# Softmax's second half moved, attention's x tiles loaded as f32 and cast on VectorE, U and W_O loaded in pieces

## What was changed

In the expert stage the softmax's second half goes from after the third branch product to after the sixth (in the last tile it stays), and the transposes of its result from after the seventh pair of branch matmuls to after the eighth. The spread matmuls and the products P stand ahead of the next tile's projection in each slot, and most of them one slot later counted from their own number, two in slot 1 and none in slot 7.

In the attention pass x is loaded as f32 by SyncE's queue into three buffers that lie over AhF, AhI, AvF and AvI, which are written only later; VectorE casts each tile to bf16 (`a_cast`), and ScalarE squares the f32 tile. SyncE loads gamma and temperature first, then x0, wqkv, x1 and x2, then the small tensors and the other x tiles. GpSimd loads U and W_O in four pieces each, one for each x tile that has landed; W_Q is loaded once wqkv is no longer needed, since nothing else lies in its place.

```diff
+SPREAD_AT = [(0,), (1, 2), (3,), (4,), (5,), (6,), (7,), ()]
@@ _vorder
         for k in range(NCH):
+            if s >= 1:
+                order += [(s - 1, "wr", w) for w in SPREAD_AT[k]]
             if s + 1 < NT:
                 order.append((s + 1, "proj", k))
-            if s >= 1:
-                order.append((s - 1, "wr", k))
@@ buffers
+    xf = [AhF.bitcast(F32), AhI.bitcast(F32), AvFI.bitcast(F32)]
+    x16 = [at(f"x16_{i}", [128, NCH * TILE], BF16, (48 + 8 * i) * KB) for i in range(3)]
@@ tensor_program
             b0 = 2 * (t % 2)
-            e.wait_ge(S[f"x_in{t % 4}"], 16 * (t // 4 + 1))
+            e.wait_ge(S["a_cast"], t + 1)
...
-        e.wait_ge(S["ld_U"], 16)
-        e.wait_ge(S["ld_WOT"], 16)
+        e.wait_ge(S["ld_U"], 64)
+        e.wait_ge(S["ld_WOT"], 64)
...
-                if more:
-                    proj(s + 1, jc)
                 if s >= 1:
                     if jc == 0:
                         e.wait_ge(S["wfm"], s)
-                    spread(s - 1, jc)
+                    for k in SPREAD_AT[jc]:
+                        spread(s - 1, k)
+                if more:
+                    proj(s + 1, jc)
...
-                if kc == (3 if last else 6):
+                if kc == (3 if last else 7):
                     weights_by_expert(s)
@@ vector_program
+        def a_cast(t):
+            e.wait_ge(S[f"x_in{t % 3}"], 16 * (t // 3 + 1))
+            if t >= 3:
+                e.wait_ge(S["a_qkv"], 3 * (t - 2))
+            e.tensor_copy(x16[t % 3], xf[t % 3]).then_inc(S["a_cast"], 1)
+
+        a_cast(0)
...
+        a_cast(1)
         a_var(0)
         for t in range(NT):
+            if t + 2 < NT:
+                a_cast(t + 2)
             if t + 1 < NT:
                 a_var(t + 1)
             a_qkv(t)
...
             for k in range(NCH):
+                if s >= 1:
+                    for w in SPREAD_AT[k]:
+                        weighted(s - 1, w)
                 if more:
                     residual(s + 1, k)
-                if s >= 1:
-                    weighted(s - 1, k)
...
-                if kc == 2:
+                if kc == (2 if last else 5):
                     softmax_back(s)
@@ scalar_program
-            e.activation(xsq, x16[t % 4], AF.Square).then_inc(S["a_sq"], 1)
+            e.activation(xsq, xf[t % 3], AF.Square).then_inc(S["a_sq"], 1)
@@ sync_program
+        def x_load(t):
+            if t >= 3:
+                e.wait_ge(S["a_cast"], t - 2)
+                e.wait_ge(S["a_sq"], t - 2)
+            e.dma_start(out=xf[t % 3], in_=dx[t * 128:(t + 1) * 128, :]).then_inc(S[f"x_in{t % 3}"], 16)
+
+        e.dma_start(out=gammaS, in_=dw["gamma"]).then_inc(S["ld_gamma"], 16)
+        e.dma_start(out=tempS, in_=dw["temp"]).then_inc(S["ld_temp"], 16)
+        x_load(0)
+        e.dma_start(out=wqf, in_=dw["wqkvT"]).then_inc(S["ld_wqkv"], 16)
+        x_load(1)
+        x_load(2)
...
+        for t in range(3, NT):
+            x_load(t)
@@ gpsimd_program
-        for t in range(4):
-            x_load(t)
-            if t == 0:
-                load(identb, "ident", "ld_identb")
-        for t in range(4, NT):
-            x_load(t)
-        load(Ub, "U", "ld_U")
-        load(WOTb, "WOT", "ld_WOT")
+        load(identb, "ident", "ld_identb")
+        for t in range(NT):
+            e.wait_ge(S[f"x_in{t % 3}"], 16 * (t // 3 + 1))
+            dst, name = ((Ub, "U"), (WOTb, "WOT"))[t // 4]
+            piece = slice(t % 4 * 2048, (t % 4 + 1) * 2048)
+            e.dma_start(out=dst[:, piece], in_=dw[name][:, piece]).then_inc(S["ld_" + name], 16)
         load(bTb, "bT", "ld_bT")
         load(R1Tb, "R1T", "ld_R1T")
+        e.wait_ge(S["wq_c"], NCH)
+        load(WQb, "WQ", "ld_WQ")
         e.wait_ge(S["a_qkv"], 3 * NT)
-        e.wait_ge(S["a_sq"], NT)
         load(woutb, "woutT", "ld_wout")
-        e.wait_ge(S["a_gram"], NT)
-        e.wait_ge(S["a_nsq"], 2 * NT)
-        load(WQb, "WQ", "ld_WQ")
```

More of the change, by code:

```diff
@@ L148, in build_program @@
     AhI = sb("AhI", [128, NCH * D], BF16)
-    AvF = sb("AvF", [128, NCH * KR], BF16)
-    AvI = sb("AvI", [128, NCH * KR], BF16)
+    AvFI = sb("AvFI", [128, 2 * NCH * KR], BF16)
+    AvF, AvI = AvFI[:, 0:NCH * KR], AvFI[:, NCH * KR:2 * NCH * KR]
     R1Tb = nc.alloc_sbuf_tensor("R1Tb", [128, NCH * D], BF16)
@@ L219, in build_program @@
     Cb = at("Cb", [128, NCH * KR], BF16, 48 * KB)
[L221 to L228, removed]
+    xf = [AhF.bitcast(F32), AhI.bitcast(F32), AvFI.bitcast(F32)]
+    x16 = [at(f"x16_{i}", [128, NCH * TILE], BF16, (48 + 8 * i) * KB) for i in range(3)]
+    xsq = at("xsq", [128, NCH * TILE], BF16, 72 * KB)
+    wqf = at("wqf", [128, NCH * 384], F32, 32 * KB)
+    wqc = at("wqc", [128, NCH * 384], BF16, 80 * KB)
+    qk = [at(f"qk{i}", [128, 2 * TILE], BF16, (86 + 2 * i) * KB) for i in range(2)]
+    trs = [at(f"trs{i}", [128, 1024], BF16, (90 + 2 * i) * KB) for i in range(2)]
+    nsqj = at("nsqj", [128, TILE], BF16, 94 * KB)
+    ssb = [ssb0, at("ssb1", [128, TILE], F32, 95 * KB)]
     woutb = at("woutb", [128, D], BF16, 48 * KB)
@@ L256, in build_program @@
         "ld_U", "ld_WOT", "ld_WQ", "ld_R1T", "ld_WINT", "ld_Vf", "ld_Vix", "ld_WIN", "ld_Wiy",
-        "ld_WK", "ld_Wf", "x_in0", "x_in1", "x_in2", "x_in3", "y_in0", "y_in1", "y_in2", "out_st",
+        "ld_WK", "ld_Wf", "x_in0", "x_in1", "x_in2", "a_cast", "y_in0", "y_in1", "y_in2", "out_st",
         "consts", "wq_g", "wq_mean", "wq_c", "a_negm", "a_msq", "a_sq", "a_m2", "a_var", "a_ln", "a_s",
@@ L276, in a_stats @@
             b0 = 2 * (t % 2)
-            e.wait_ge(S[f"x_in{t % 4}"], 16 * (t // 4 + 1))
+            e.wait_ge(S["a_cast"], t + 1)
             if t >= 2:
                 e.wait_ge(S["a_var"], t - 1)
-            column_sums(b0, negid, x16[t % 4], S["a_negm"])
+            column_sums(b0, negid, x16[t % 3], S["a_negm"])
             e.wait_ge(S["a_sq"], t + 1)
@@ L290, in a_qkv @@
                     i = e.matmul(bank[4 + g % 2], wqc[:, c * 384 + oc * 128:c * 384 + (oc + 1) * 128],
-                                 rch(x16[t % 4], c), start=(c == 0), stop=(c == NCH - 1))
+                                 rch(x16[t % 3], c), start=(c == 0), stop=(c == NCH - 1))
                 i.then_inc(S["a_qkv"], 1)
@@ L913, in sync_program @@
     def sync_program(e):
-        for dst, name in ((wqf, "wqkvT"), (gammaS, "gamma"), (tempS, "temp"), (identf, "ident"),
-                          (alphaS, "alpha"), (alpha16, "alpha16"), (r1bS, "r1b"),
+        def x_load(t):
[9 more added lines that the diff above has]
+        x_load(2)
+        for dst, name in ((identf, "ident"), (alphaS, "alpha"), (alpha16, "alpha16"), (r1bS, "r1b"),
                           (r2bS, "r2b"), (ebS, "eb"), (nvinvS, "nvinv"), (selS, "sel")):
-            key = {"wqkvT": "ld_wqkv", "ident": "ld_identf"}.get(name, "ld_" + name)
+            key = {"ident": "ld_identf"}.get(name, "ld_" + name)
             e.dma_start(out=dst, in_=dw[name]).then_inc(S[key], 16)
+        for t in range(3, NT):
+            x_load(t)
         def load(s):
@@ L923, in sync_program @@
         e.wait_ge(S["a_qkv"], 3 * NT)
-        e.wait_ge(S["a_sq"], NT)
+        e.wait_ge(S["a_msq"], NT)
         e.dma_start(out=maskS, in_=dw["mask"]).then_inc(S["ld_mask"], 16)
```

## The computation

```python
def attn(x):                        # x is layer-normed before; 8 heads of 16 channels
    xn  = x * rsqrt(mean(x*x) + eps) * norm_weight
    q, k, v = split(xn @ w_qkv.T)   # 384 columns
    q = l2norm(q, over tokens) * exp(temperature); k = l2norm(k, over tokens)
    return (softmax(q @ k.T) @ v) @ w_out.T     # 16x16 per head

def branch(Q, K, V, W, U, b):       # KEXP = 8 experts of rank 64
    prod = (Q @ V) * cumsum(K @ W, over tokens)
    h = gelu(Q @ router_w1.T + router_b1)
    weights = softmax(h @ router_w2.T + router_b2 + expert_bias)     # over 8 experts
    return ((prod * weights) @ U + weights @ b) / (token number)

def ffn(x):                         # x is layer-normed before
    Q, K = x @ W_Q.T, x @ W_K.T
    invQ, invK = Q @ W_inv.T, K @ W_inv.T
    out = branch(Q, K, V_fwd, W_fwd, U_fwd, b_fwd) \
          + alpha * branch(invQ, invK, W_inv_exp, V_inv, U_inv, b_inv)
    return out @ W_O.T

x = x + attn(layernorm(x));  x = x + ffn(layernorm(x))
```

## Where the time went without the edit

| | before |
|---|---|
| time, median of 3 runs | 959.0 us |
| the profiled execution's own time | 956.46 us |
| its span on the slowest core (core 0) | 954.8 us |
| spans of the other cores | 943.9 to 950.1 us |
| TensorE busy (PE) | 899.9 us, 94% |
| VectorE busy (DVE) | 452.0 us, 47% |
| ScalarE busy (ACT) | 262.0 us, 27% |
| GpSimd busy (POOL) | 224.8 us, 24% |
| DMA moved | 64.08 MB, mean 67 GB/s |

### Its profile

One profiled execution on the slowest core, in us unless ns is written; L12 is line 12 of the kernel. 1 busy time (PEld: TensorE's weight loads), 2 busy tenths in 40 slices (PEclk: granted clock), 3 DMA queues, 4 the chain that ended last, 5 costly groups with the idle time before them and its releaser, 6 DMA issues.

```text
span 954.8 us, 12470 instructions; the slowest of 8 cores (943.9 to 954.8 us)
## 1 busy us (share of the span) xinstructions
PE 899.9 (94%) x4297; PEld 402.8 (42%) x4297; DVE 452.0 (47%) x656; ACT 262.0 (27%) x389; POOL 224.8 (24%) x203
## 2 busy tenths in 40 slices
PE   2699999999999999999999999999999999989998
PEld 0244444444444444444444444444444444434443
DVE  1333323223322466726817745682783666363173
ACT  2467321431112513131330412223041231311200
POOL 1001000000000471242416317133440722520000
PEclk9799999999999999999999999999999999999999
DMA  9468999117242000120030030013004002001102
GB/s 171 76 116 139 175 214 155 35 39 121 57 132 89 1 1 1 76 102 1 34 144 0 2 143 34 1 51 126 1 1 177 1 1 89 1 1 45 45 1 88
DMA packets 10892, 64.08 MB, mean 67 GB/s; under 512 B 2512, under 2 KB 2896, under 8 KB 7248
## 3 DMA queue, kind: packets, MB, share of 16 engines
q0 software_dynamic: 3456, 27.99, 17.4%
q1 hardware_dynamic: 7376, 35.31, 9.8%
HBM read 74.50 MB, written 16.78 MB: 96 GB/s over the span
## 4 chain that ended last, share of the span: by engine, by line
PE 85%; DVE 5%; DMA 5%; issue 3%; ACT 1%; DVEq 0%; ACTq 0%; POOLq 0%
PE pb L422 22%; PE pb L456 21%; PE pb L336 16%; PE pb L470 11%; PE pb L290 4%; DMA WQb<-WQ 3%; PE pb L272 3%; DVE smxQ L703 2%; DMA x<-xT 2%; PE pb L466 1%; PE pb L462 1%; PE pb L438 1%; PE pb L432 1%; DVE P L686 1%; ACT xsq L790 1%
## 5 line engine op out<-in xcount | busy, mean ns | idle before, releaser
L885 ACT ACTIVATE hsb<-pb,r1bS 128x512 bf16<-128x512 f32 x128 | 87.7, 687 | 228.3 <-PE pb L422 227.8
L470 PE MATMUL pb<-P,UO 128*128 128x512 bf16 x512 | 121.9, 379 | 4.4 <-DVE P L686 4.4
L456 PE MATMUL pb<-yn,R1Tb 128*128 128x512 bf16 x512 | 122.2, 382 | 1.7 <-DVE cumS L680 1.7
L422 PE MATMUL pb<-yn,AhF 128*128 128x512 bf16 x512 | 121.0, 379 | 1.5 <-DVE R1Tb L587 1.0
L422 PE MATMUL pb<-yn,AhI 128*128 128x512 bf16 x512 | 114.5, 380 | 0.0
L669 DVE TENSOR_TENSOR_SCAN cumS<-onesCol,carry,pb 128x512 f32<-128x512 f32 x56 | 71.6, 1279 | 74.3 <-PE pb L456 74.3
L999 POOL TENSOR_TENSOR yn<-ybuf,accM 128x512 bf16<-128x512 f32 x56 | 68.9, 1268 | 156.8 <-ACT accM L905 156.8
L470 PEld LDWEIGHTS pb<-P,UO 128*128 128x128 bf16 x512 | 49.9, 97 | 65.1 <-issue 7.2
L422 PEld LDWEIGHTS pb<-yn,AhF 128*128 128x128 bf16 x512 | 49.7, 98 | 62.7 <-issue 3.3
L456 PEld LDWEIGHTS pb<-yn,R1Tb 128*128 128x128 bf16 x512 | 49.6, 100 | 61.2 <-issue 5.0
L422 PEld LDWEIGHTS pb<-yn,AhI 128*128 128x128 bf16 x512 | 49.3, 98 | 60.4 <-issue 2.0
(11 more groups left out here) (178 smaller groups left out, 987.8 us busy)
## 6 DMA issues: line engine op xcount, KB each, us to landing
ybuf<-xT SPq DMA_DIRECT2D x8, 2048.0 KB, 8.0
outT<-ybuf SPq DMA_DIRECT2D x32, 512.0 KB, 2.7
x<-xT POOLq DMA_DIRECT2D x8, 1024.0 KB, 12.7
Ub<-U POOLq DMA_DIRECT2D x1, 2048.0 KB, 23.3
WOTb<-WOT POOLq DMA_DIRECT2D x1, 2048.0 KB, 35.3
R1Tb<-R1T POOLq DMA_DIRECT2D x1, 2048.0 KB, 47.5
WQb<-WQ POOLq DMA_DIRECT2D x1, 2048.0 KB, 32.9
WINTb<-WINT POOLq DMA_DIRECT2D x1, 2048.0 KB, 23.1
```

Of the source, the lines that this page charges most:

```text
L422: i = e.matmul(bank[n % 2], w[:, c * D + jc * 128:c * D + (jc + 1) * 128], rch(yn[s % 2], c), start=(c == 0), stop=(c == NCH - 1))
L456: i = e.matmul(bank[k], w[:, c * KR + (kc % 4) * 128:c * KR + (kc % 4 + 1) * 128], rch(yn[s % 2], c), start=(c == 0), stop=(c == NCH - 1))
L470: i = e.matmul(bank[k], UO[:, kc * D + dc * 128:kc * D + (dc + 1) * 128], rch(P2, kc), start=False, stop=(kc == NCH - 1))
L885: e.activation(hsb[n % 6], bank[n % 2], AF.Gelu, bias=r1bS[:, k % 8:k % 8 + 1]).then_inc(S["gelu"], 1)
```

## A guess before measuring

TensorE, busy 94% of the span, was taken to bound the kernel. The terms summed as 959 - 13 (expert stage) + 12 (attention pass) - 4 (start and weights) = 954 us, put at 953, between 941 and 966.

## Timing with the edit

The kernel now needs 1.6% less time.

The changed kernel takes 942.71 us (median; before 958.44 us beside it). The ratio is 0.9839, 95% interval 0.9817 to 0.9862: faster by 1.6%, clear of noise and inside 2%.

A forecast was written before the change was run, and what follows sets the result against it.

The forecast's parts named there:

- The softmax's wait is a meeting with GpSimd, and three products later it is over: Expert tiles: the 2910 ns multiplication of 8 columns collides with GpSimd's centring and scaling, finished three products later.
- 10 us back from it: Expert tiles: moving the softmax's second half recovers 10 us of TensorE's 11.4 us in five waits for VectorE's scans.
- 3 us back from the spread matmuls: Expert tiles: issuing spread matmuls a slot earlier removes most of the 4.4 us wait for products P, 3 us.
- the slot of lead: Expert tiles: spread matmuls issued a slot earlier, claimed to remove most of the P wait, 3 us.
- The cast sits in a loop and five tiles lose 2.4 us each: Attention pass: a 2.9 us cast between copy and variance makes the loop 11.4 us plus hand-overs; 12 us lost.
- 4 us from an earlier start and weights in time: Start: x0 sooner but wqkv later, 2 us gained; U, W_O and W_Q landing in time, 2 us.
- The slower side, a cast of 4.4 us and crowded DMA engines: Attention pass: unaccelerated cast, x, U and W_O crowding DMA; seven tiles lose 5 us each, 979 us; slower 0.05.
- its two ends: Around the attention pass: 2 us gained at the start, 2 us from U, W_O and W_Q landing in time.
- the expert stage's term: Expert stage: 13 us gained, 10 from the scan waits and 3 from the P wait.

The follow-up runs named there:

- the expert half: Kernel before with only the softmax's second half, its transposes and the spread matmuls and products moved, attention pass and loads as before: 937.08 us against 959.3, ratio 0.9763.

## Review

### Why the prediction named the places and missed the sizes

The main cause of the measured gain is that VectorE no longer waits for GpSimd in the softmax's second half. A multiplication of 8 columns, both operands in SBUF, stood 4.38 us in five of the eight tiles on the slowest core while GpSimd scaled the next tile; TensorE then waited up to 2.3 us for the scan behind it. With only the softmax moved the kernel took 944.2 us against 959.3, and the expert stage of the slowest core 13.9 us less; with nothing moved and one operand laid in PSUM, 944.1 us. The changed kernel took 942.7 us: moving the spread matmuls and products gained some 7 us more, and the new attention pass gave most of that back.

The forecast was 953 us, a change of -6 us; -15.7 us was measured, inside the range of 941 to 966 but far from its middle. Point by point:

- *The softmax's wait is a meeting with GpSimd, and three products later it is over.* Right, and shown by the run with one operand in PSUM, where the multiplication took 0.17 us in every tile. The Trainium skill, page "SBUF — State Buffer", section "SBUF: two separate sides", says that a VectorE operation with two SBUF inputs and a GpSimd operation that reads SBUF share a pair of ports, which the first to start holds for its whole instruction. The trace agrees that they exclude each other, but the wait was 4.38 us, nearly four of GpSimd's multiplications of 1.16 us, not the rest of one.
- *10 us back from it.* Mis-sized: 13.9 us in the expert stage. I took the 11.4 us of waits and rounded down; but one wait was also followed by a stretch at half the clock, 1.7 us, which no list of waits shows. What the last 0.8 us are stays open.
- *3 us back from the spread matmuls.* This term failed most: 7.1 us. I read it off the 4.4 us of waits for the product P, and gave the slot of lead as the reason. In the one tile read from the timeline of the kernel before, TensorE lost about 1.2 us at the step to the output matmuls: 0.27 us before the first of them and 0.9 us before the one that needs the last P. The slot of lead was the wrong reason: with only the order inside the slot changed and no lead, the expert half took 937.0 us, with the lead 937.1, and the lead is worth at most 0.4 us of the stage. The trace points to GpSimd again: VectorE's sums of squares, third in their slot, came 0.3 us after GpSimd's add had begun and took 1222 ns in the mean, so VectorE fell behind TensorE; with the product first they start 0.3 us ahead of that add and take 793 ns, and GpSimd's adds stretch from 1297 to 1474 ns, for which no wait of TensorE is seen. No run separated the faster sums from the earlier place of the product.
- *The cast sits in a loop and five tiles lose 2.4 us each.* Right in mechanism. The cast took 2.29 us, not 2.9, and a tile 11.2 us instead of 9.3; from the first q, k, v matmul to the first fold matmul the pass grew by 8.9 us (71.0 to 79.9) instead of 12. With the cast moved behind the first eviction the time fell to 932.7 us and a tile to 9.3 us.
- *4 us from an earlier start and weights in time.* About 2 us: the first q, k, v matmul came 1.1 us sooner, and the fold to the router's first matmul took 0.8 us less. x0 landed at 13.2 us instead of 16.5, but the second tile's cast, 2.2 us in the chain of waits, took most of that back. That wqkv now comes behind x0 cost nothing: the second scaling of its weights still began 3.3 us sooner (23.2 instead of 26.5 us).
- *The slower side, a cast of 4.4 us and crowded DMA engines.* Not seen. The cast ran at the faster pace, and in the run with the cast moved a tile took 9.3 us although the DMA engines were busy for 97% of the pass. The Trainium skill, "VectorE: DVE Perf Modes", section "The perf-mode tier table (the rule you actually need)", gives a copy out of SBUF in f32 twice the plain rate, 1227 ns for 2048 elements. The 2287 ns for 4096 here agree.

In sum: expected -13 + 12 - 4 = -5 us; measured on core 0 -21.3 in the expert stage, +8.9 in the pass, -1.9 at its two ends, -14.3 us. The step that failed is the size of the expert stage's term: I put 13 us on it, from two lines of waits that hold 15.8 us, and the stage gave 21.3. That is 8.3 us of the 9.3 by which the sum was off; the pass, 3.1 us cheaper than forecast, went the same way, and the ends, 2.1 us short, the other.

The slowest core counts. Before, the cores had between one and five long waits each; their expert stages took 641.9 us (one wait) to 651.1 us (five), their spans 943.9 to 954.8 us. After, the stage took 629.5 to 629.8 us on every core and the spans lay between 937.8 and 940.5. So the slowest core gained most: its span fell by 14.3 us, that of the core with one wait by 6.8.

### What to carry to other kernels

A VectorE operation whose time in the profile does not fit its size may be waiting inside its own row: look at what GpSimd runs at that moment, and give the operation a PSUM operand or another moment. When a new operation is put on an engine that is only half busy, write down the loop that closes through it, and put it where the loop does not pass: moving the same cast from ahead of the variance to behind the first eviction gained 10 us, and a tile then took no longer than without a cast (9.3 us). Price a bottleneck's stall by the length of the whole stage, not by its wait rows alone, since small gaps and a fallen clock stand beside them.

### What the runs showed of the hardware that was not expected

- VectorE can lose several turns in a row to GpSimd: 4.38 us for 8 columns, ending within 0.03 us of the end of GpSimd's run. In other tiles (on core 3, for example) the same operation took 1.02 us inside such a run, and why is open.
- Who starts first decides who waits: the same pair of sums took VectorE 1222 ns and GpSimd 1297 ns in the mean in one order, 793 and 1474 ns in the other.
- An idle stretch of TensorE of 2.21 us was followed by a drop of the granted clock to 1.2 GHz that cost 1.7 us; in the kernel before it fell once in the expert stage on seven of the eight cores, though the slowest core had five such waits.
